# A transformer stack of eight layers on eight cores: the first stage's engine programs reordered, weight sums moved to the expert stage, activation tables loaded

**Trace summary.** The page is one execution under the profiler, slowest core; times in us unless marked ns, Lnnn a source line. Parts: engine busy times, 40 slices in busy tenths (PEclk is TensorE's granted clock), DMA queues, the critical chain, the costliest instruction groups (busy, mean ns, idle before and its releaser), DMA issues.

```text
span 246.1 us, 6281 instructions; the slowest of 8 cores (243.9 to 246.1 us)
## 1 busy us (share of the span) xinstructions
PE 218.0 (89%) x2526; PEld 185.5 (75%) x2527; DVE 163.2 (66%) x394; ACT 133.6 (54%) x280; POOL 103.9 (42%) x117
## 2 busy tenths in 40 slices
PE   0058998899999989999999999999999998999993
PEld 0035588886989988999998977666789977889352
DVE  0799577855744377645556797998666756485791
ACT  2478382366635276455553627778766327772342
POOL 1397121099560049978870108990000069101300
PEclk9999999999999999999999999999999999999999
DMA  6999999996712003553000590000100000000001
GB/s 165 304 330 329 331 330 319 349 297 169 238 35 98 0 3 128 191 195 128 3 0 3 163 273 21 4 0 5 6 1 3 0 3 0 4 4 3 0 3 43
DMA packets 11740, 27.55 MB, mean 112 GB/s; under 512 B 4094, under 2 KB 5246, under 8 KB 10688
## 3 DMA queue, kind: packets, MB, share of 16 engines
q1 hardware_dynamic: 11472, 26.33, 34.2%
q0 software_dynamic: 240, 0.83, 1.1%
HBM read 26.86 MB, written 0.26 MB: 110 GB/s over the span
## 4 chain that ended last, share of the span: by engine, by line
PE 73%; DVE 11%; ACT 4%; DMA 4%; POOL 3%; issue 3%; SPq 1%; DVEq 0%; POOLq 0%; ACTq 0%
PE moe_ps_g L1419 8%; PE moe_ps_u L1419 7%; PE moe_ps_y L1437 7%; DMA wkv_xs<-in_x_all 4%; PE ret_ps_bank L189 3%; PE ca_ps_s L1806 3%; PE ca_ps_o L1818 2%; PE wkv_ps_sum L646 2%; PE ca_ps_m L1785 2%; ACT causal_prob L2064 2%; PE wkv_ps_free L189 2%; PE swi_ps_g L1419 2%; PE ca_ps_q L1832 2%; PE causal_ps_s L2094 2%; PE swi_ps_u L1419 2%
## 5 line engine op out<-in xcount | busy, mean ns | idle before, releaser
L1302 POOL TENSOR_TENSOR experts_low<-ahead_moe_raw,experts_high 128x768 fp32r<-128x768 f32 x18 | 34.9, 1951 | 21.3 <-ACT experts_high L1253 21.3
L189 PE MATMUL wkv_ps_free<-all_ones_bf 128*128 128x128 bf16 x304 | 21.1, 234 | 13.1 <-POOL wkv_shift L473 13.1
L189 PEld LDWEIGHTS wkv_ps_free<-all_ones_bf 128*128 128x128 bf16 x304 | 19.5, 106 | 16.4 <-issue 15.0
L1660 DVE TENSOR_REDUCE ca_neg_max<-ca_ps_m 128x2 fp32r<-128x512 f32 x32 | 20.5, 685 | 2.5 <-PE ca_ps_m L1785 2.4
L1737 ACT ACTIVATE ca_prob<-ca_ps_s 128x512 f32<-128x512 f32 x32 | 16.9, 599 | 7.3 <-PE ca_ps_s L1806 6.9
L1345 DVE TENSOR_TENSOR moe_hid_l<-moe_hid,moe_hid_h 128x512 fp32r<-128x512 f32 x12 | 13.2, 1098 | 8.2 <-ACT moe_hid_h L1285 8.2
L895 POOL TENSOR_TENSOR experts_low<-ahead_moe_raw,experts_high 128x768 fp32r<-128x768 f32 x8 | 16.3, 2058 | 1.2 <-DVE ret_yn L852 1.0
L1311 DVE TENSOR_TENSOR moe_silu<-moe_silu,moe_ps_u 128x512 f32<-128x512 f32 x12 | 8.3, 688 | 10.9 <-ACT moe_silu L1259 10.9
L1419 PE MATMUL moe_ps_g<-experts_xh,experts_high 128*128 128x256 f32 x52 | 14.2, 294 | 1.3 <-POOL experts_low L1302 1.3
L1437 PE MATMUL moe_ps_y<-experts_high,moe_hid_h 128*128 128x256 f32 x52 | 14.8, 285 | 0.4 <-DVE moe_hid_l L1380 0.4
L1253 ACT CAST experts_high<-ahead_moe_raw 128x768 fp32r<-128x768 f32 x18 | 14.9, 829 | 0.4 <-PE moe_ps_y L1437 0.3
(11 more groups left out here) (403 smaller groups left out, 647.8 us busy)
## 6 DMA issues: line engine op xcount, KB each, us to landing
ahead_moe_raw<-in_moe_w SPq DMA_DIRECT2D x13, 768.0 KB, 5.5
swi_w_swi_raw<-in_swi_w SPq DMA_DIRECT2D x1, 2304.0 KB, 10.8
wkv_xs<-in_x_all SPq DMA_DIRECT2D x4, 512.0 KB, 8.4
all_v<-in_ctx SPq DMA_DIRECT2D x2, 1024.0 KB, 13.3
all_vt<-in_ctx_t SPq DMA_DIRECT2D x1, 2048.0 KB, 25.0
all_bit_wq<-in_ca_k SPq DMA_DIRECT2D x1, 1024.0 KB, 18.1
ahead_ret_pack<-in_ret_pack SPq DMA_DIRECT2D x1, 1024.0 KB, 20.2
all_bit_raw<-in_bit_gate_w SPq DMA_DIRECT2D x1, 1024.0 KB, 22.4
```

Of the source, the lines that this page charges most:

```text
L189: nc.tensor.matmul(bank[:, 0:P], g.ones_bf[:], g.ones_bf[:], start=True, stop=True)
L1302: nc.gpsimd.tensor_tensor(g.low[:, t % ring], g.moe_raw[:, t % RAW], g.high[:, t % ring], ALU.subtract).then_inc(low_ready, 1)
L1660: nc.vector.tensor_reduce(neg_max[:, u % 2, :, m, MAXROW:MAXROW + 1], ps_m[(NBLK * u + m) % 3][:], AX.X, ALU.max, negate=True).then_inc(ma ...
```

**Timings so far.**

| | us |
|---|---|
| median of 3 runs (lowest to highest) | 248.23 (247.06 to 248.9) |
| the profiled execution's own time | 247.97 |
| its span, slowest core (all cores) | 246.1 (243.9 to 246.1) |
| first product of the expert stage in the chain of waits | 73.91 |

**Reference program.**

```python
x = x + tanh(g_xattn[0]) * wkv(layernorm(x), ctx)           # the first stage, with its fp8 product
x = x + tanh(g_ffn[0])   * fp8_matmul(layernorm(x), input2)
x = x + tanh(g_xattn[1]) * retention(layernorm(x), ctx)
x = x + tanh(g_ffn[1])   * routed_experts(layernorm(x))      # 32 experts, top 6, and a shared one
x = x + tanh(g_xattn[2]) * channel_attention(layernorm(x), ctx)
x = x + tanh(g_ffn[2])   * swiglu(layernorm(x))
x = x + tanh(g_xattn[3]) * causal_attention(layernorm(x), ctx)
x = x + tanh(g_ffn[3])   * bit_linear_glu(layernorm(x))      # gamma_w = mean(|w|) of three weights

# wkv, one step of its scan over time, for each channel (k = layernorm(x), v = ctx):
y_t = (e1 * aa + e2 * vt) / (e1 * bb + e2)     # e2 = exp(u + k_t), weights relative to a running maximum
aa, bb = decay * aa + exp(k_t) * vt, decay * bb + exp(k_t)
# fp8_matmul: x and the weight are scaled, rounded to float8 e4m3, multiplied, and scaled back
```

**Patch.** In the first stage GpSimd weighs three batches in place of four, and VectorE the other thirteen in three operations that all stand ahead of the products with the context. `state_b(0)` so waits for VectorE's first weighing too. TensorE takes the four `state_b` groups and `own_rows` first, then `state_a`; the 40 filler matmuls between the sums are replaced by 4, and the fillers at the start go from 16 and 20 to 48. ScalarE computes the first four batches' exponentials before the decay terms. VectorE adds the denominator in one operation, which GpSimd did in two. Three rounding steps of the fp8 weight, which stood ahead of the quotient, go behind it: one while the result is turned, two beside the next normalisation. ScalarE takes one `sum_sizes` in retention and two in the expert stage, and loads its table sets by named instructions, in place of one-column activations and automatic loads; the set for the logarithm now named also holds the exponential. The remaining hunks, left out, remove the tiles and semaphores of those one-column activations and do the same replacement in the later stages.

```diff
@@ -350,13 +349,13 @@
 
     PARTS = [range(n * BL, (n + 1) * BL) for n in range(LOADS)] + [range(B, B + NT)]
 
-    BY_POOL = BL
+    BY_POOL = 3
 
     def wait_weighed(eng, n):
 
         wait(eng, weighed, min(BL * (n + 1), BY_POOL))
         if BL * (n + 1) > BY_POOL:
-            eng.wait_ge(eb_ready, max(n - 1, 1))
+            eng.wait_ge(eb_ready, max(n, 1))
 
     block = g.block
 
@@ -389,23 +388,25 @@
 
     @block.scalar
     def _(act):
+        nc.scalar.preload_act_table_set("exp_and_others")
+
+        def exponentials(n):
+            act.wait_ge(shift_ready, n + 1)
+            for b in range(n * BL, (n + 1) * BL):
+                nc.scalar.activation(e[:, b], xs[:, b], ACT.Exp, bias=shift[:, b:b + 1],
+                                     scale=norm.rstd[:, b:b + 1]).then_inc(e_ready, 1)
+
+        exponentials(0)
         act.wait_ge(pack_loaded, 16)
         nc.scalar.activation(td_row, td_row, ACT.Exp).then_inc(exp_td, 1)
         nc.scalar.activation(ch[:, 0], decay_in[:, 0], ACT.Exp).then_inc(exp_td, 1)
         act.wait_ge(exp_td, 1)
         nc.scalar.activation(lag[:], td_row, ACT.Exp, scale=age[:, 0:1]).then_inc(lag_ready, 1)
-
-        def exponentials(n):
-            act.wait_ge(shift_ready, n + 1)
-            for b in range(n * BL, (n + 1) * BL):
-                nc.scalar.activation(e[:, b], xs[:, b], ACT.Exp, bias=shift[:, b:b + 1],
-                                     scale=norm.rstd[:, b:b + 1]).then_inc(e_ready, 1)
-
-        exponentials(0)
+        exponentials(1)
         nc.scalar.copy(g.ident[:], ident).then_inc(consts_ready, 1)
         nc.scalar.copy(g.pick[:], pick).then_inc(consts_ready, 1)
-        for n in range(1, LOADS):
-            exponentials(n)
+        exponentials(2)
+        exponentials(3)
         act.wait_ge(shift_ready, LOADS + 1)
         for r in range(NT):
...
@@ -413,15 +414,13 @@
         nc.scalar.activation(g.gates[:], gates_in, ACT.Tanh).then_inc(g.gates_ready, 1)
         act.wait_ge(exp_td, 2)
         nc.scalar.activation(ch[:, 1], ch[:, 0], ACT.Exp, scale=-1.0).then_inc(exp_td, 1)
-        act.wait_ge(setup, 5)
+        act.wait_ge(setup, 3)
         nc.scalar.activation(ch[:, 5], ch[:, 3], ACT.Exp).then_inc(e12_ready, 1)
         act.wait_ge(k_made, 1)
         for h in range(CH):
             own = ps_k[:, h].rearrange("p (b t) -> p b t", t=TO)
             nc.scalar.activation(e1[:, h, :, 1:SEQ], own, ACT.Exp, bias=ch[:, 3, h:h + 1]).then_inc(e12_ready, 1)
             nc.scalar.activation(e2[:, h], own, ACT.Exp, bias=ch[:, 4, h:h + 1]).then_inc(e12_ready, 1)
-        act.wait_ge(late_loaded, 16)
-        nc.scalar.activation(w_in, w_in, ACT.Identity, scale=scales[:, 1:2]).then_inc(w_scaled, 1)
         act.wait_ge(sum_b_made, 1)
         nc.scalar.copy(sums[:, 0], ps_sum[0]).then_inc(sums_ready, 1)
         act.wait_ge(decay_ready, 2)
@@ -429,8 +428,7 @@
         for h in range(CH):
             nc.scalar.activation(decay[:, h], decay[:, h], ACT.Identity, scale=ch[:, 1, h:h + 1]).then_inc(
                 decay_spread, 1)
-        act.wait_ge(ones_ready, 1)
-        nc.scalar.activation(log_loaded[:, 0:1], g.ones_bf[:, 0:1], ACT.Ln).then_inc(log_ready, 1)
+        nc.scalar.preload_act_table_set("natural_log_exp_and_others")
         act.wait_ge(sum_a_made, 1)
         nc.scalar.copy(sums[:, 1], ps_sum[1]).then_inc(sums_ready, 1)
         act.wait_ge(state_a_made, 1)
@@ -438,10 +436,11 @@
         for h in range(CH):
             nc.scalar.activation(e1v[:, h, :, 0], ps_state[1][:, h], ACT.Identity, scale=ch[:, 5, h:h + 1]).then_inc(
                 first_terms, 1)
-        for h in range(CH):
-            act.wait_ge(den_ready, h + 1)
-            nc.scalar.activation(rough[:, h], den[:, h], ACT.Ln).then_inc(log_ready, 1)
-        act.wait_ge(log_ready, CH + 1)
+        act.wait_ge(late_loaded, 16)
+        nc.scalar.activation(w_in, w_in, ACT.Identity, scale=scales[:, 1:2]).then_inc(w_scaled, 1)
+        act.wait_ge(den_ready, 1)
+        nc.scalar.activation(rough[:], den[:], ACT.Ln).then_inc(log_ready, 1)
+        act.wait_ge(log_ready, 1)
         nc.scalar.activation(rough[:], rough[:], ACT.Exp, scale=-1.0).then_inc(rough_ready, 1)
         act.wait_ge(kv_loaded, 16)
         for b in range(NT):
...
@@ -476,9 +475,9 @@
         scales_and_shifts(0)
         scales_and_shifts(1)
         pool.wait_ge(lag_ready, 1)
-        weigh(0, 1, 2)
+        weigh(0, 1)
         scales_and_shifts(2)
-        weigh(3)
+        weigh(2)
         scales_and_shifts(3)
         scales_and_shifts(4)
         nc.gpsimd.dma_start(g.ca_sel[:], a["ca_sel"]).then_inc(g.ca_sel_loaded, 16)
@@ -488,13 +487,8 @@
         nc.gpsimd.tensor_scalar(e2[:, :, :, 0:1], e2[:, :, :, 0:1], first, None, ALU.add).then_inc(first_added, 1)
         pool.wait_ge(first_v_ready, 1)
         nc.gpsimd.tensor_tensor(num[:, :, :, 0], num[:, :, :, 0], first_v[:], ALU.add).then_inc(first_added, 1)
-        pool.wait_ge(first_added, 1)
-        for h in range(CH):
-            pool.wait_ge(scanned, h + 1)
-            nc.gpsimd.tensor_tensor(den[:, h], e2[:, h], sb[:, h, :, 0:TO], ALU.add).then_inc(den_ready, 1)
         fp8_norm.on_gpsimd(nc, pool, g)
         pool.wait_ge(first_added, 2)
-        pool.wait_ge(den_ready, CH)
         pool.wait_ge(ones_ready, 2)
 
     @block.vector
...
@@ -540,23 +534,25 @@
             dve.wait_ge(v_loaded[n // 2], 16)
             nc.vector.tensor_tensor(xs[:, rows(n)], e[:, rows(n)], g.v[:, rows(n)], ALU.mult).then_inc(ev_ready, 1)
 
-        for n in range(LOADS):
+        for n in range(2):
+            statistics(n)
+            moments(n)
+        channel_constants()
+        const.on(nc.vector.tensor_scalar(ch[:, 3], ch[:, 2], -1.0, None, ALU.mult))
+        const.on(nc.vector.tensor_tensor(ch[:, 4], decay_in[:, 1], ch[:, 2], ALU.subtract))
+        for n in range(2, LOADS):
             statistics(n)
             moments(n)
         own_statistics()
         moments(LOADS)
-        channel_constants()
         const.on(nc.vector.tensor_copy(g.fp8_scales[:], scales))
-        const.on(nc.vector.tensor_scalar(ch[:, 3], ch[:, 2], -1.0, None, ALU.mult))
-        const.on(nc.vector.tensor_tensor(ch[:, 4], decay_in[:, 1], ch[:, 2], ALU.subtract))
         const.on(nc.vector.reciprocal(inv[:], scales))
         const.on(nc.vector.tensor_copy(g.ident_bf[:], ident))
-        weigh(BL, 3 * BL)
-        times_v(0)
-        times_v(1)
+        weigh(BY_POOL, 2 * BL)
+        weigh(2 * BL, 3 * BL)
         weigh(3 * BL, B)
-        times_v(2)
-        times_v(3)
+        for n in range(LOADS):
+            times_v(n)
         dve.wait_ge(late_loaded, 16)
         dve.wait_ge(e12_ready, 1 + 2 * CH)
         nc.vector.tensor_tensor(num[:], e2[:], vt, ALU.mult).then_inc(num_made, 1)
...
@@ -575,22 +571,20 @@
 
         for h in range(CH):
             scan(sb, e1, h).then_inc(scanned, 1)
+        dve.wait_ge(first_added, 2)
+        dve.wait_ge(scanned, CH)
+        nc.vector.tensor_tensor(den[:].rearrange("p h b t -> p (h b) t"), e2[:].rearrange("p h b t -> p (h b) t"),
+                                sb[:].rearrange("p h b t -> p (h b) t")[:, :, 0:TO], ALU.add).then_inc(den_ready, 1)
         dve.wait_ge(e1v_made, 1)
         for h in range(CH):
             dve.wait_ge(first_terms, h + 1)
             scan(sa, e1v, h).then_inc(sums_done, 1)
-        dve.wait_ge(first_added, 2)
         for h in range(CH):
             dve.wait_ge(sums_done, h + 1)
             nc.vector.scalar_tensor_tensor(num[:, h], sa[:, h, :, 0:TO], -1.0, num[:, h], ALU.mult,
                                            ALU.subtract).then_inc(sums_done, 1)
         dve.wait_ge(setup, const.n)
-        dve.wait_ge(w_scaled, 1)
-        to_fp8 = e4m3_steps(nc, g.fp8_wq[:], w_in, w_power[:])
-        rounding = Steps(dve, fp8_steps)
-        rounding(to_fp8[0]())
-        rounding(to_fp8[1]())
-        rounding(to_fp8[2]())
+        dve.wait_ge(den_ready, 1)
         dve.wait_ge(rough_ready, 1)
         nc.vector.tensor_tensor(den[:], den[:], rough[:], ALU.mult).then_inc(product_ready, 1)
         dve.wait_ge(sums_done, 2 * CH)
@@ -599,7 +593,11 @@
         for h in range(CH):
             nc.vector.scalar_tensor_tensor(num[:, h], den[:, h], 2.0, scaled[:, h], ALU.subtract,
                                            ALU.mult).then_inc(y_ready, 1)
+        to_fp8 = e4m3_steps(nc, g.fp8_wq[:], w_in, w_power[:])
+        rounding = Steps(dve, fp8_steps)
         rounding.on(nc.vector.tensor_tensor(g.fp8_factor[:], inv[:, 0:1], inv[:, 1:2], ALU.mult))
+        dve.wait_ge(w_scaled, 1)
+        rounding.on(to_fp8[0]())
         dve.wait_ge(yt_made, 1)
         dve.wait_ge(g.gates_ready, 1)
         add_tiles(nc, dve, g, [ps_y[:, r] for r in range(NT)], g.gates[:, 0:1], x_done, stats_done)
...
@@ -607,7 +605,8 @@
         dve.wait_ge(fp8_steps, rounding.n)
         fp8_norm.on_vector(nc, dve, beside=[
```

(59 more changed lines are left out.)

**Effect.** Run time stayed within half a per cent, down by 0.35%.

| | before | changed |
|---|---|---|
| median of 20 runs each, us | 247.45 (246.73 to 248.9) | 246.91 (245.7 to 249.89) |
| ratio, 95% interval | 1 | 0.9965 (0.9951 to 0.9979) |
| spans of the cores in the profiled execution, us | 243.9 to 246.1 | 243.1 to 245.5 |
| quotient ready (end of its last operation), median of the 8 cores, us | 37.7 | 33.5 |
| from the fourth group's variance to there, median of the 8 cores, us | 21.6 | 18.4 |

The account below looks back on a forecast made before the run. Up to the first experts' product a chain through the engines bounds, behind it a nine-tenths-busy TensorE, so only the first stage's earlier hand-on counts: 4.8 less 1.85, some 3 us, off 248.23 us; predicted 245.1 us, range 242.8 to 247.6.

Parts of the forecast that it names:

- waits left over: First stage: some of VectorE's waiting remains after the change, giving back 0.5 us of the gain.
- The two waits of VectorE for TensorE's sums: First stage: waits of 2.59 us (turned denominator sum) and 1.43 us (numerator's first terms) both close, 4.0 us won.
- Three rounding steps leave the chain: First stage, ahead of the quotient: steps of 0.35, 0.44 and 0.70 us leave the chain, 1.5 us won.
- the denominator's addition enters it: First stage: VectorE takes over this addition, costing 0.7 us by the other operations of that size.
- the first two steps: First stage: closed waits 4.0 us, rounding steps 1.5 us, less the addition's 0.7; quotient about 4.8 us earlier at best.
- GpSimd's tiny shift: First stage: the fourth group's shift may fall into VectorE's weighing and delay the last exponentials; half a chance of 1.2 us, 0.6.
- Two rounding steps beside the norm: Behind the quotient: two steps, 1.14 us, stand beside GpSimd's 0.70 us in forming the next norm; 0.45 us given back.
- Retention passes the gain on: Retention, a fixed program of TensorE, hands on the first stage's gain of some 3 us.
- Two weight sums in the expert stage: Expert stage, on ScalarE, which has slack there: two weight sums may cost 0.3 us.
- a falling clock: First stage: TensorE idles between sums, stays at half clock; with the blocked shift 250 us; chance of slower 0.08.
- the table loads by hand: ScalarE's table loads: loading wins little, as the loads before were mostly in idle time.

**Why the prediction was wrong: one small term was ten times its size.**

The main cause of the small result is the last of the three weight sums. It was put on ScalarE ahead of the last pair's silu in the expert stage, and costs 3.1 us there, while the first stage gave 3.2 us in the median of the cores, where its terms add up to 3.7 (4.8 less 0.6 for a late shift and 0.5 for waits left over). The prediction had 0.3 us for the sums and nothing for the clock behind them. (Its 2.95 us off 248.23 us give 245.3 and not 245.1, which changes nothing.) With that one sum moved to the front of the same stage the kernel took 244.44 us where the one before took 248.66 beside it, ratio 0.9825 (0.9791 to 0.9859), in place of 0.9965 (0.9951 to 0.9979) with the change as it stands.

- **The two waits of VectorE for TensorE's sums would close, 4.0 us, as the sums come late behind fillers and a cold start.** Right. They were 2.59 and 1.43 us and are gone from the changed kernel's timeline. With TensorE's old order and fillers put back alone (on the kernel whose last sum was moved out of the way), 2.05 and 0.63 us of them came back on the slowest core and the quotient was ready 2.3 us later in the median. The cold start is in the rows too: before, the first eight products of a sum took 1.08 us, at 16.75 us, and in the changed kernel the first 24 took 1.78 us, 0.94 us behind the 48 fillers that now stand together. Order, clock and number of fillers (36 fewer between the sums, 24 fewer in all) were not parted by a run.
- **Three rounding steps leave the chain, 1.5 us, and the denominator's addition enters it, 0.7 us.** Seen together with the waits: from the last product with the context to the quotient it took 7.6 us on every core of the changed kernel, and 11.2 to 12.7 before, 11.7 in the median. That is 4.1 us where the first two steps forecast 4.8; on the kernel before's slowest core (12.6) it was 5.0. The 0.5 us kept for waits left over so was about right in the median. No run had these two alone.
- **GpSimd's tiny shift may fall into VectorE's weighing, half a chance of 1.2 us.** Right in kind and near in size. On four of the eight cores the last product with the context ended 11.3 to 11.5 us after the fourth group's variance, on the others 9.8 to 10.4. The shift took 0.78 us there and 0.27 on the others, 0.5 of some 1.5 us. The rest goes with its late start, 2.5 to 2.7 us after the variance where it was 1.4 on three of the others, behind GpSimd's weighing, which had waited 1.1 us: the program was later by more than the 0.4 us forecast. In the four further traces with these programs of GpSimd, ScalarE and VectorE it came on 3 of 32 cores, so four of eight was partly bad luck. The Trainium skill, page SBUF — State Buffer, section "SBUF: two separate sides", says that GpSimd and VectorE hold a shared port pair by an exclusive lock for a whole instruction, VectorE also when both its inputs are in SBUF and GpSimd's instruction reads SBUF; by that rule a shift that asks after the weighing began waits for its end, and the trace agrees: on the slowest core a weighing began at 18.08 us and took 1.48, and the shift began at 18.84 and ended at 19.62, 0.06 us after it.
- **Two rounding steps beside the norm cost 0.45 us.** Too high: from the quotient's turning to retention's first product it took 10.15 us after 10.01, so 0.14 us.
- **Retention passes the gain on.** Right: the quotient came 4.0 us earlier on the slowest profiled core (35.16 against 39.14) and the first expert product 3.7 us earlier.
- **"Two weight sums in the expert stage, where ScalarE has slack, may cost 0.3".** This step failed. It gave no row for the slack. On the page ScalarE is about half busy in most slices of that stage, and such a share says nothing of the place: at the last pair the silu, VectorE's product, ScalarE's rounding and TensorE's last products follow one another with no other pair to fill in. The sum delayed the silu, and TensorE's idle time ahead of its last products went from 0.44 to 2.05 us. That is 1.6 us; with the sum behind the stage's first silu, beside the one that stood there already, 1.6 us came back in every core's trace. The place and not the work was the cost.
- **The clock behind it was not in the sum at all.** After those 2.05 us of idle time TensorE's granted clock was 0.83 over the ten microseconds around, and the last products and the fillers behind them took 1.5 us more. With 36 filler products in the idle time, and the sum where it was, the clock stayed at 1.0 on all cores, the 1.5 us came back, and the 1.6 us did not: 246.01 us where before was 248.38, ratio 0.989. The Trainium skill, page TensorE: Matmul & The Clock Gate, section "What's actually happening", puts it so that the throttled state is the default and activity releases it, with two states, 1.2 and 2.4 GHz; the trace agrees, as one of the 18 products followed the other by 0.21 us in the slow stretch and by 0.12 us before, and the 18 took 3.01 to 3.92 us on the eight cores and 2.41 before. The prediction did name a falling clock, but in the first stage, where it did not come in either kernel's trace: the 92 fillers took 5.30 us on every core. It is no empty threat there. On one core of the run with the fillers in the idle time, and on one of the run with both sums behind the first silu, they took 6.92 us. On the second of these the granted clock was 0.79 over 28 to 36 us, and VectorE's adding started 1.5 us after the quotient in place of 0.5, on the slowest core of that run.

The sum in that place alone, in the kernel before, made it 1.1% slower (2.8 us), so it needs nothing of the first stage. On the slowest cores of the two profiled executions the balance is 4.0 us of an earlier quotient, less 1.6 and 1.5 us for the sum and some 0.3 us elsewhere: 0.6 us, as the spans have it (246.1 and 245.5). Over 20 executions it is 0.9 us. The balance is no closer than that, since the 4.0 us hold some luck of when the loads came.

What the table loads by hand bring was not measured alone. The Trainium skill, page ScalarE: Activation LUTs, section "Table sets: the hidden batching unit", says that the set for the logarithm holds the exponential too; the trace agrees, with two loads of 1.28 us in the first stage in place of three. The load that went stood while VectorE had other work, the rounding steps among it. With those gone it would have counted: by the timeline of the kernel before, VectorE began the rounding steps at 35.41 us and ScalarE ended the operation behind the load at 36.10, so some 0.7 us of the load would have been waited for, an estimate.

**What to carry to other kernels.**

Work that is moved into an engine's slack has to be put where the engine's next operation is not waited for: here an engine that was half idle over a pipelined stage had none in the stage's last turn. Ask there for each moved operation what follows it on its engine and who waits for that. A wait of two microseconds on TensorE cost another 1.5 us behind it in clock, on 15 of 16 cores, so price both, and look at the granted clock in a window right behind any new idle time.

**What the runs showed of the hardware.**

- A TensorE that idled for 2.05 us ran slower for a while: 0.83 granted over 126 to 136 us, on all eight cores of the changed kernel. In the kernel before with the late sum alone it came on seven cores, and core 1 idled as long (2.03 us) and read 1.00 over 130 to 140 us: the fall is not certain. In the kernel before, with 0.44 us of idle time there, it was seen on no core.
- The granted-clock column does not show the cold start. It reads 1.00 for this stretch of the kernel before (core 4), where 16 fillers of 128 columns take 1.86 us, 116 ns each; 92 of them take 5.30 us later, 58 ns each. The time of a filler is the better gauge there.

```profile
12.00:15.00 3.00, 1.86 (x16) 1.63 (x16) 2.93 (x12) 2.95 (x8) 2.75 (x6) 1.00 1.06 381
34.00:38.00 4.00, 4.00 (x75) 4.00 (x73) 3.90 (x9) 3.97 (x5) 0.00 (x0) 1.00 0.95 325
```

- An earlier first stage can meet the weights' transfer: with two of the changed kernel's sums in retention, the first waited 4.5 to 4.8 us for its weight on three of the cores, and the way to the last products grew by 1.3 to 1.7 us on three.
